# Two moves in the first steps: the fourth pair's maximum scores, and a batch's statistics with two weight sums

### Which function is being tuned?

```python
x = x + attn(_layernorm(x))      # q, k, v per head; softmax(q k^T / 8) v; times Wp, plus bp
x = x + ffn(_layernorm(x))
...
def attn:
    logits = jnp.einsum('bhne,bhme->bhnm', q, k)
    attn = jax.nn.softmax(logits, axis=-1)
...
def ternary_quant(w):
    scale = 1.0 / jnp.clip(jnp.mean(jnp.abs(w)), 1e-05)
    wq = jnp.clip(jnp.round(w * scale), -1.0, 1.0) / scale
```

### What was edited?

Three things move and nothing is added or removed. On TensorE, the rough scores of pair 3 are issued ahead of the queries and keys of pair 4. On VectorE, in step 0, the statistics of batch 2 come ahead of the maximum of pair 5 instead of behind it. The two reductions over the feed-forward weights (`psums`) are done in step 0, also ahead of that maximum, and no longer in step 4; what follows from `SUMS`, a small matmul on TensorE and the clipping of its result on VectorE, is done three and more steps earlier too.

```diff
-SUMS = 4
+SUMS = 0
...
             queries_keys(3)
             max_scores(2)
+            max_scores(3)
             queries_keys(4)
-            max_scores(3)
             max_scores(4)
             first_shift_turned()
...
+                if t == 0:
+                    norm_stats(x_stats_batch(b, j))
+                    weights(t)
                 for p in sum(max_pairs(t), []):
                     max_out(p)
-                if x_stats_batch(b, j) is not None:
+                if t > 0 and x_stats_batch(b, j) is not None:
                     norm_stats(x_stats_batch(b, j))
-                weights(t)
+                if t > 0:
+                    weights(t)
```

### Where does the old version spend its time?

How to read it: one execution, slowest core, us unless ns; L and a number is a source line. 1 busy time by engine, 2 the same in 40 slices (tenths; PEclk the granted TensorE clock), 3 DMA queues, 4 the chain that set the end, 5 groups by cost and what they waited for, 6 DMA issues and landing times.

```text
span 1024.3 us, 39369 instructions
## 1 busy us (share of the span) xinstructions
PE 998.8 (98%) x16095; PEld 789.2 (77%) x16095; DVE 874.0 (85%) x1769; ACT 721.8 (70%) x1104; POOL 858.1 (84%) x834
## 2 busy tenths in 40 slices
PE   7889999999999999999999999999999999999998
PEld 5667777877777787777787777877777877778886
DVE  6898888888788888888888888888888888489998
ACT  5667666767666666766676676677666666679996
POOL 5789989989899999999999999999999997944442
PEclk8999999999999999999999999999999999999999
DMA  6112323222333222223323322223233232221111
GB/s 142 33 29 52 51 58 59 36 45 51 72 51 51 49 55 50 50 51 72 52 51 52 58 59 52 42 42 71 50 52 51 52 51 46 48 50 33 43 32 53
DMA packets 186770, 53.64 MB, mean 52 GB/s; under 512 B 168160, under 2 KB 186336, under 8 KB 186592
## 3 DMA queue, kind: packets, MB, share of 16 engines
q1 hardware_dynamic: 184512, 50.59, 27.1%
q10 hardware_dynamic: 2080, 0.52, 0.2%
HBM read 7.21 MB, written 4.19 MB: 11 GB/s over the span
## 4 chain that ended last, share of the span: by engine, by line
PE 90%; DVE 4%; ACT 2%; issue 2%; POOL 1%; DMA 1%; SPq 0%; DVEq 0%; POOLq 0%; ACTq 0%
PE S L574 15%; PE PV L596 8%; PE S L566 8%; PE PV L598 6%; PE PV L597 6%; PE QK L531 5%; PE QK L533 5%; PE QK L532 5%; PE M L544 5%; PE misc L632 3%; PE misc L631 3%; PE misc L630 3%; PE misc L610 2%; PE misc L612 2%; PE misc L611 2%
## 5 line engine op out<-in xcount | busy, mean ns | idle before, releaser
L1020 POOL TENSOR_TENSOR pl<-p 128x1024 f16<-128x1024 f32 x256 | 484.7, 1893 | 65.4 <-ACT p L834 65.0
L834 ACT ACTIVATE p<-S,s_exp 128x1024 f32<-128x1024 f32 x256 | 285.1, 1114 | 124.3 <-PE S L574 124.2
L1187 DVE TENSOR_REDUCE negmax<-M 128x4 f32<-128x1024 f32 x252 | 307.5, 1220 | 49.2 <-PE M L544 46.1
L842 ACT ACTIVATE QKh<-QK 128x512 f16<-128x512 f32 x251 | 149.8, 597 | 135.4 <-PE QK L533 135.3
L596 PEld LDWEIGHTS PV<-V,p 128*128 128x128 bf16 x2048 | 185.2, 98 | 58.4 <-issue 34.2
L596 PE MATMUL PV<-V,p 128*128 128x65 f16 x2048 | 215.7, 194 | 4.5 <-DVE O L1201 2.0
L1207 DVE TENSOR_TENSOR QKl<-QK,QKh 128x512 f16<-128x512 f32 x251 | 172.8, 689 | 52.3 <-ACT QKh L842 51.6
L597 PE MATMUL PV<-V,p 128*128 128x64 f16 x2048 | 213.4, 192 | 0.0
L598 PE MATMUL PV<-V,pl 128*128 128x65 f16 x2048 | 212.5, 194 | 0.0
L597 PEld LDWEIGHTS PV<-V,p 128*128 128x128 bf16 x2048 | 189.2, 98 | 0.0
L598 PEld LDWEIGHTS PV<-V,pl 128*128 128x128 f16 x2048 | 188.8, 97 | 0.0
(11 more groups left out here) (185 smaller groups left out, 2269.4 us busy)
## 6 DMA issues: line engine op xcount, KB each, us to landing
result<-X SPq DMA_DIRECT2D x16, 256.0 KB, 2.3
X<-in_L_attn_query SPq DMA_DIRECT2D x7, 512.0 KB, 5.9
OT<-O SPq DMA_TRANSPOSE x64, 4.4
shift<-negmax SPq DMA_TRANSPOSE x63, 2.3
O<-in_L_attn_Wk ACTq DMA_DIRECT2D x2, 256.0 KB, 4.1
O<-in_L_attn_Wq SPq DMA_DIRECT2D x2, 256.0 KB, 4.7
O<-in_L_attn_Wv SPq DMA_DIRECT2D x1, 512.0 KB, 4.2
w<-in_L_ffn_w SPq DMA_DIRECT2D x2, 256.0 KB, 5.3
```

The source lines that it names most:

```text
L834: e.activation(p32[r][:, :, :, :].rearrange("p i m n -> p (i m n)"), S[:, :], ACT.Exp, scale=s_exp[:, :]).then_inc(s_ex, 1)
L1020: e.tensor_tensor(pl[r][:, :, :, :].rearrange("p i m n -> p (i m n)"), p32[r][:, :, :, :].rearrange("p i m n -> p (i m n)"), p_high(r).rea ...
L1187: e.tensor_reduce(dst[:, :, NB * jj:NB * jj + NB], max_bank(p)[:, :].rearrange("p (i t m) -> p i t m", i=2, t=NB), AX.X, ALU.max, negate=T ...
```

### How fast was the old version?

| | us |
|---|---|
| median of 3 runs | 1026.02 (1025.53 to 1026.77) |
| the profiled execution's own time | 1026.16 |
| its span | 1024.3 |
| TensorE busy in the span | 998.8 (98%) |
| VectorE busy | 874.0 (85%) |
| GpSimd busy | 858.1 (84%) |
| ScalarE busy | 721.8 (70%) |
| TensorE busy, 19 to 26 us | 5.80 of 7.00, granted clock 0.51 |
| TensorE busy, 26 to 32 us | 4.35 of 6.00, granted clock 1.00 |
| TensorE busy, 38 to 46 us | 8.00 of 8.00, granted clock 1.00 |
| TensorE busy, 46 to 54 us | 6.68 of 8.00, granted clock 1.00 |
| TensorE busy, 62 to 78 us | 13.98 of 16.00, granted clock 1.00 |
| VectorE busy, 62 to 78 us | 15.58 of 16.00 |

### What happened to the run time?

The kernel needs nearly the same time, 0.15% less.

| | before | after |
|---|---|---|
| median (22 runs each), us | 1026.02 | 1024.37 |
| lowest to highest, us | 1025.36 to 1026.89 | 1024.02 to 1025.51 |
| span of the profiled execution, us | 1024.3 | 1023.1 |
| TensorE busy, whole span, us | 998.8 | 998.3 |

The ratio of the times is 0.9985, with a 95% interval of 0.998 to 0.9991: 1.65 us less. It lies inside the forecast range (1022.5 to 1025.7) and 0.47 us above the forecast of 1023.9. That is 0.16% less: within 0.2% (forecast at 0.44), and not faster by more than that (0.50).

The account below looks back on a forecast made before the run. TensorE was taken to set the pace of nearly the whole span, still waiting for other engines in the first 80 us. Gains of 0.4 + 0.7 + 1.2 = 2.3 us, less 0.2 for new waits, gave 1023.9 us, range 1022.5 to 1025.7.

Parts of the forecast that it names:

- The fourth scores fit into TensorE's gap, and the fifth queries and keys still start at once: TensorE, idle 0.99 us until 18.67: the fourth pair's scores (0.61 us) fit there; the fifth pair's queries and keys stay at 18.67.
- The earlier fourth maximum brings 0.4 us, through the transposed shift on ScalarE: VectorE's maximum moves from 20.40 to about 19.2; ScalarE's shift at 22.26 follows, about 0.4 us earlier, after its weight splitting.
- What is won stays won: After the first 80 us TensorE is all but full, so the forecast gain lasts to the end.
- 0.7 us from the statistics: VectorE: statistics moved into 2.47 us of idle time until 27.02 no longer push the low part at 28.84; 0.68 us.
- 1.2 us from the sums: VectorE's two sums at 42.00 leave the queue, shortening it by 1.2 us; TensorE's wait of 1.32 us at 52.12 pays.
- The clock is open: TensorE's clock, at half speed from 19 to 26 us, was left undecided in the forecast.
- the rival: Low-clock stretch shifts, covers 4.35 us of full-clock matmuls between 26 and 32 us; near 1028.1 us; slower had chance 0.06.

### Why was the prediction right in size and partly wrong in its terms?

The main cause: in the first 55 us TensorE waits less for VectorE, because work that others didn't wait for was moved from in front of a low part that TensorE needs, or from a crowded step, into idle time. Measured with TensorE's clock kept up in both kernels by four more transposes, the start of the ninth pair's exponentials, counted from one early matmul, came down from 38.13 to 36.95 us, by 1.18 us; at the last of the 256 pairs 0.71 us of that was left (869.23 and 868.52 us). The medians of these two kernels are 1025.46 and 1024.35 us, 1.11 us apart, taken on two chips. The measured gain of the whole change was 1.65 us; what is missing is laid to TensorE's clock below.

Each move made alone, and measured to the ninth pair, gave 0.12 us (scores), 0.65 us (statistics) and 0.40 us (sums): together 1.17 us, so they add up there. At the last pair the statistics alone had gained 0.78 us and the sums alone 0.46 us, but the scores alone had lost 0.73 us. So it is the two moves on VectorE that carry the gain. In the medians the single moves (1025.70 us for the scores, 1025.62 for the statistics, 1025.51 for the sums, beside 1026.04) are too small to be told from nothing; their sizes rest on one trace each.

The size came out in part by luck: the terms of the sum gave half of what was forecast, and a gain through the clock, which the forecast had not put in, made up for some of it.

Step by step:

- **The fourth scores fit into TensorE's gap, and the fifth queries and keys still start at once.** Right. They ran at 18.19 us, and the wait behind them, for the weights' low part, was 0.24 us instead of 0.99.
- **The earlier fourth maximum brings 0.4 us, through the transposed shift on ScalarE.** Mis-sized: 0.12 to 0.13 us. The forecast took the 0.38 us of ScalarE's idle time ahead of the transposed shift as room. That idle time belonged to an execution in which TensorE ran at half speed from 19 to 26 us. With the clock up, the unchanged kernel's ScalarE splits weights until 21.48 us and takes the shift at 21.49, with no idle time, and it stays full until the first exponentials. An earlier maximum has almost nothing to shorten there. And further on the move can cost: see "What is won stays won".
- **0.7 us from the statistics.** Right: 0.65 us in the trace with that move alone. They stood between a maximum and the low part that TensorE waited for, and with them moved that wait of 0.77 us was gone.
- **1.2 us from the sums.** Wrong: 0.40 us with that move alone. The step that failed is that a queue shorter by 1.2 us makes the later wait of 1.32 us shorter by as much. The sums took 1.19 us of VectorE's queue. Two of its instructions in between, low parts of queries and keys, wait for ScalarE: once the sums were gone, they had 0.18 and 0.31 us of idle time, and started 0.60 and 0.73 us after the start of the instruction ahead, where it had been 0.34 us both times. That took back 0.65 us, and smaller differences of that kind most of the rest. The queue was only partly a backlog. The wait went from 1.31 to 0.99 us, which gives 0.32. Moving the small matmul for the sums out of TensorE's sixth step gives 0.14 there, and having it in the second costs 0.12 (third exponentials 16.35 us for 16.23). That makes 0.32 + 0.14 - 0.12 = 0.34 of the 0.40 us; the rest I have not traced.
- **What is won stays won.** Not for the scores' move. The distance between the two traces was 1.45 us from the ninth pair on, and dropped once, to 1.22, when a transposed shift landed late at 204 us. All three traces of kernels with the moved scores have a wait there (0.22 us, 0.34 with four more transposes, 0.56 with the scores moved alone), and none of the other five, among them the ones where the statistics or the sums alone had brought the work 0.65 and 0.40 us forward. With the scores moved alone a second wait of 0.32 us followed at 840 us. The five executions of that kernel at a mean granted clock of 1.000 took 1025.42 to 1026.15 us, all of them longer than the ten such executions of the unchanged kernel (1024.99 to 1025.40). The DMA transpose of the attention output that is issued next took 2.91 to 3.11 us in the three traces, and 2.28 to 2.78 us in the five. Whether the move causes this, and how, is not shown; the statistics and the sums moved without the scores, which may be the better change, were not tried.
- **The clock is open.** It was the right thing to leave open, but it went the other way than the rival had it. The rival, 1028.1 us by a low stretch that begins or ends later, did not happen in its size: the stretch did begin later in the trace after (23.3 us instead of 19.0), but it was shorter. The sum of the terms was too high by 1.1 us (2.3 forecast, 1.18 measured at the ninth pair), and the clock made up for some of that: 1.65 less 1.11 leaves about 0.5 us that the shortened waits don't explain.

For that last part the evidence is this. A low stretch in the first 26 us costs up to the ninth exponentials 1.02 us (39.15 for 38.13) when it begins at 19 us, 0.83 us (38.96 for 38.13) when it begins at 23.4 us, and 0.59 us (37.54 for 36.95) in the changed kernel; at the last pair it is 0.94, 0.74 and 0.28 us. So by the traces 0.46 or 0.66 us of the gain is the clock's, as the one or the other trace of the unchanged kernel is taken. The times agree: the ten executions of the unchanged kernel with a mean clock of 1.000 took 1024.99 to 1025.40 us (median 1025.15, against 1026.12 for all 65 whose clock is on record), and the eight of the changed kernel with 0.999 took 1024.02 to 1024.33 us (median 1024.11). That is 1.0 us at a high clock on both sides, and 0.6 us of the 1.65 are left.

That the changed kernel has low stretches less often is not shown. Its mean clock was 0.997 or less in 5 of 22 executions, the unchanged kernel's in 31 of 65, and in 1 of 22 of the two kernels with the four transposes. But the mean is over the whole execution, and it also falls when the clock is low at the very end, where TensorE has no work left and it costs nothing: with the statistics moved alone the trace has 1.00 in the first 38 us, 0.50 from 1020 us on, and a mean of 0.998, the same mean as the trace after with its stretch at 23.3 us. The kernel with the scores moved alone had 0.997 or less in 3 of 11 executions, those with the statistics or the sums alone in 5 of 11 each; these numbers are too small to say which move matters. And the median of the kernel before with four transposes in TensorE's longest gap, 1025.46 us, is not told from 1026.15 by timing alone (ratio 0.9994, 0.9985 to 1.0003).

The Trainium skill, in "TensorE: Matmul & The Clock Gate", Part 1 (The HAM clock gate), says that the clock that this gate grants has just two levels, 1.2 and 2.4 GHz, and that the number of matmuls at the low one when a kernel starts varies from run to run of the same kernel. This case agrees with the two levels: the durations are 0.27 or 0.42 us for the same matmul, at a granted clock of 1.00 or 0.50. What varies here lies later than the start: the unchanged kernel had its low stretch at 19 us in one trace and at 23.4 us in another.

### What carries over to other kernels?

A trace is one execution. Before a small gain is worked out from an idle time, look whether the stretch ran at full granted clock; an idle time of 0.38 us in a stretch at 0.51 was gone at 1.00, and with it most of one term. Work that stands in front of an instruction for which the bounding engine waits is worth its whole length when it moves into idle time (0.65 of 0.68 us); work further up a queue is worth only what is left after the engine's own later waits have been subtracted (0.40 of 1.2 us). To size single moves of some tenths of a microsecond, hold the clock up in both kernels and measure in the traces between two fixed instructions, since the executions of one kernel spread over 1.5 us. Measure to the end of the kernel too: the scores' move had won 0.12 us at the ninth pair and lost 0.73 us at the last.

### What did the hardware show that I had not expected?

TensorE fell to half speed with no idle time longer than 1.0 us in the 11 us before it: in the first trace of before at 19.0 us, behind gaps of 0.69, 0.70 and 0.99 us. In three traces of kernels with the same order of work up to 19 us it did not fall there. Four transposes of 0.66 us together, put into one gap of 0.99 us, went with a full clock in the trace and with only 1 of 11 executions at 0.997 or less.
